# Attention software pipeline: another order of the work inside each slot, on TensorE, ScalarE, VectorE and GpSimd

## What was changed

On TensorE, both projections move ahead of the maxima and logits; the waits that stood inside the projections stand between the other steps, with a weight load that drains the engine. On ScalarE the exponentials, the inverse and the high half of K go ahead of the router's copies. On VectorE the normalised heads and the residual go ahead of the router's small steps. On GpSimd the K sum of RoPE is taken at the end of its own slot and not in the next one. No computation is added or left out, apart from one more of those weight loads.

```diff
@@ -602,12 +602,6 @@
                     to = images(psum[:, BANK_QK[side], :], WIDE)
                     pe.matmul(to, hi, x_hi[odd][:, :, 0:WIDE], start=True, stop=False)
                     pe.matmul(to, hi, x_lo[odd][:, :, 0:WIDE], start=False, stop=False)
-                    if side == K and exists(before(g, j, 3)):
-                        weigh_inputs(*before(g, j, 3))
-                    if side == Q:
-                        halves_done(g, j)
-                        if exists(before(g, j, 1)):
-                            scores_inputs(*before(g, j, 1))
                     pe.matmul(to, lo, x_hi[odd][:, :, 0:WIDE], start=False, stop=True).then_inc(proj_done, 1)
 
                 def values(g, p, odd):
@@ -724,58 +718,53 @@
                         pe.wait_ge(h1_done, g + 2)
                     pe.matmul(psum[:, spread_bank(g, i), 0:T], ones[0:QT, :], weight_diag[:, 4 * i:4 * i + 4, :], start=True, stop=True).then_inc(spread_done, 1)
 
-                def halves_done(g, j):
-                    if exists(before(g, j, 2)):
-                        pe.wait_ge(logits_half, PAIRS * g + j - 1)
-                    if exists(before(g, j, 3)):
-                        pe.wait_ge(weigh_half, PAIRS * g + j - 2)
-
                 def slot(g, j, odd):
                     out_proj = j == 3 and exists(g - 1) and not (known(g) and g > LAST)
                     first, second, third = before(g, j, 1), before(g, j, 2), before(g, j, 3)
                     odd3 = odd if j >= 3 else 1 - odd
                     if out_proj:
                         project_out(g - 1, 0)
+                        project_out(g - 1, 1)
                     if exists(g) and exists(v_item(g, j, odd)):
                         values(*v_item(g, j, odd))
+                    if exists(g):
+                        project(g, j, odd, K)
+                        project(g, j, odd, Q)
                     if out_proj:
-                        project_out(g - 1, 1)
+                        project_out(g - 1, 2)
+                    if j == 0 and exists(g - 2):
+                        centre_h(g - 2)
+                    if exists(third):
+                        weigh_inputs(*third)
                     if exists(second):
                         maxima(*second)
                         logits(*second, 0)
-                    if out_proj:
-                        project_out(g - 1, 2)
-                    if exists(g):
-                        project(g, j, odd, K)
                     else:
-                        if exists(third):
-                            weigh_inputs(*third)
                         pe.ldweights(headrows[:, :], tile_position=(0, 0))
                     if exists(third):
                         weigh(*third, odd3, 0)
                     if j == 1 and exists(g - 3):
                         spread(g - 3, 1)
-                    if exists(g):
-                        project(g, j, odd, Q)
-                    else:
-                        halves_done(g, j)
-                        if exists(first):
-                            scores_inputs(*first)
-                        pe.ldweights(headrows[:, :], tile_position=(0, 0))
+                    if exists(second):
+                        pe.wait_ge(logits_half, PAIRS * g + j - 1)
+                    if exists(first):
+                        scores_inputs(*first)
+                    pe.ldweights(headrows[:, :], tile_position=(0, 0))
                     if exists(first):
                         scores(*first, 0)
                     if exists(second):
                         logits(*second, 1)
                     if exists(third):
+                        pe.wait_ge(weigh_half, PAIRS * g + j - 2)
+                    if exists(first):
+                        pe.wait_ge(scores_half, PAIRS * g + j)
+                    pe.ldweights(headrows[:, :], tile_position=(0, 0))
+                    if exists(third):
                         weigh(*third, odd3, 1)
                     if exists(first):
-                        pe.wait_ge(scores_half, PAIRS * g + j)
-                        pe.ldweights(headrows[:, :], tile_position=(0, 0))
                         scores(*first, 1)
                     if out_proj:
                         project_out(g - 1, 3)
-                    if j == 0 and exists(g - 2):
-                        centre_h(g - 2)
                     if j == 0 and exists(g - 3):
                         spread(g - 3, 0)
                     if j == 1 and exists(g - 2):
@@ -867,18 +856,19 @@
                     nc.scalar.activation(scales[:, bass.ds(g, 1), i * T:i * T + T], psum[:, spread_bank(g, i), 0:T].unsqueeze(1), ACT.Copy).then_inc(scales_done, 1)
 
                 def slot(g, j, odd):
+                    if exists(before(g, j, 3)):
+                        exponent(*before(g, j, 3))
+                    if exists(g - 1):
+                        inverse(g - 1, j)
+                    if exists(before(g, j, 1)):
+                        high_k(*before(g, j, 1))
                     if j == 1 and exists(g - 3):
                         keep_scales(g - 3, 0)
                     if j == 1 and exists(g - 2):
                         square_h(g - 2)
-                    if exists(before(g, j, 3)):
-                        exponent(*before(g, j, 3))
-                    if exists(g - 1):
-                        inverse(g - 1, j)
                     if exists(g) and exists(v_item(g, j, odd)):
                         high_values(*v_item(g, j, odd))
                     if exists(before(g, j, 1)):
-                        high_k(*before(g, j, 1))
                         high_q(*before(g, j, 1))
                     if j == 2 and exists(g - 2):
                         norm3(g - 2)
@@ -973,23 +963,21 @@
                         weights_sum(dve, g - 3)
                     if exists(before(g, j, 3)):
                         low_prob(*before(g, j, 3))
-                    if j == 1 and exists(g - 3):
-                        weights_diag(dve, g - 3, 1, weight_diag)
-                    if weigh_last:
-                        weights_first(dve, g - 3)
-                    if weigh_last:
-                        weights_second(dve, g - 3)
                     if j == 3 and exists(g - 2):
                         dve.wait_ge(router_done, g - 1)
                     if exists(g - 1):
                         normalise(g - 1, j)
+                    if j == 0 and exists(g - 2):
+                        add_residual(g - 2)
+                    if j == 1 and exists(g - 3):
+                        weights_diag(dve, g - 3, 1, weight_diag)
                     if exists(g) and exists(v_item(g, j, odd)):
                         low_values(*v_item(g, j, odd))
                     if exists(g):
                         rope(g, j, K)
-                    if j == 0 and exists(g - 2):
-                        add_residual(g - 2)
                     if weigh_last:
+                        weights_first(dve, g - 3)
+                        weights_second(dve, g - 3)
                         weights_diag(dve, g - 3, 0, weight_diag)
                     if j == 1 and exists(g + 1):
                         low_x(g + 1, 1 - odd)
@@ -1049,10 +1037,11 @@
                     if exists(before(g, j, 2)):
                         negate(*before(g, j, 2))
                     if exists(before(g, j, 1)):
-                        rope_sum(*before(g, j, 1), K)
                         rope_sum(*before(g, j, 1), Q)
                         low_k(*before(g, j, 1))
                         low_q(*before(g, j, 1))
+                    if exists(g):
+                        rope_sum(g, j, K)
 
                 for j in range(PAIRS):
                     slot(0, j)
```

## The program it belongs to

```python
h = tok(x, ...)                                  # patches, LayerNorm, dense: (64, 49, 128)
# attention, on _layernorm(h)
xn = rms_norm(x, gamma)
q, k, v = split(xn @ w_qkv)                      # 8 heads of 64
q, k = apply_rope(q), apply_rope(k)
attn = softmax(einsum('bhnd,bhmd->bhnm', q, k) * d ** -0.5)
out = einsum('bhnm,bhmd->bhnd', attn, v)
h = h + out.reshape(b, n, h * d) @ w_out
# experts, on _layernorm(h)
probs = softmax(x @ Wg)
top_p, _ = top_k(probs, 2)
top_p = top_p / sum(top_p)                       # two weights for each token
for i in range(2):
    out += einsum(gelu((x * top_p[i]) @ W1 + b1), W2) + sum(b2)
```

## The kernel as it stood

| | before |
|---|---|
| median of three runs | 697.98 us |
| profiled execution | 700.58 us |
| its span | 698.7 us |
| mean granted TensorE clock | 0.932 |
| TensorE matmul busy | 630.7 us (90%) |
| VectorE busy | 490.0 us (70%) |
| GpSimd busy | 449.2 us (64%) |
| ScalarE busy | 437.5 us (63%) |

### One profiled run, no edit

The page is one execution under the profiler, slowest core; times in us unless marked ns, Lnnn a source line. Parts: engine busy times, 40 slices in busy tenths (PEclk is TensorE's granted clock), DMA queues, the critical chain, the costliest instruction groups (busy, mean ns, idle before and its releaser), DMA issues. The chain is left out here.

```text
span 698.7 us, 17367 instructions
## 1 busy us (share of the span) xinstructions
PE 630.7 (90%) x5894; PEld 461.9 (66%) x5934; DVE 490.0 (70%) x782; ACT 437.5 (63%) x692; POOL 449.2 (64%) x433
## 2 busy tenths in 40 slices
PE   2799957898988979898987989999999999999997
PEld 1355525665766756665754767788787878787885
DVE  3322225576766555667443999999999999999996
ACT  0065642455565425554435778888888888888885
POOL 0232106667656545756530778898998989898996
PEclk9999966799999778999768999999999999999999
DMA  8878601111111111111100300000000000000000
GB/s 203 231 204 221 176 1 70 49 66 54 62 52 55 48 39 48 59 49 48 49 25 1 120 1 0 13 2 12 0 11 0 11 0 11 0 11 0 2 11 12
DMA packets 19478, 35.47 MB, mean 51 GB/s; under 512 B 3324, under 2 KB 12668, under 8 KB 19420
## 3 DMA queue, kind: packets, MB, share of 16 engines
q1 hardware_dynamic: 18016, 31.65, 15.1%
q10 hardware_dynamic: 1404, 2.98, 1.7%
HBM read 20.17 MB, written 1.61 MB: 31 GB/s over the span
## 5 line engine op out<-in xcount | busy, mean ns | idle before, releaser
L1311 POOL TENSOR_TENSOR hidden<-act_out 128x392 f32<-128x392 f32 x256 | 276.3, 1097 | 57.2 <-ACT act_out L1269 51.4
L1269 ACT ACTIVATE act_out<-scaled,vec 128x784 f32<-128x784 f32 x256 | 237.6, 946 | 47.4 <-POOL hidden L1311 25.1
L1206 DVE TENSOR_TENSOR scaled<-psum,scales 128x784 f32<-128x784 f32 x256 | 243.6, 969 | 14.6 <-PE psum L1142 9.0
L1161 PE MATMUL psum<-hidden,w_sb 128*128 128x392 f32 x384 | 157.0, 491 | 0.0
L1140 PE MATMUL psum<-f_hi,w_hi 128*128 (+1 forms) x256 | 143.9, 562 | 2.7 <-DVE f_lo L1197 2.2
L921 DVE TENSOR_TENSOR term<-psum,const 128x392 f32<-128x392 f32 x128 | 66.2, 560 | 38.2 <-PE psum L611 32.7
L1142 PE MATMUL psum<-f_hi,w_lo 128*128 (+1 forms) x256 | 87.8, 343 | 0.0
L1141 PE MATMUL psum<-f_lo,w_hi 128*128 (+1 forms) x256 | 87.5, 342 | 0.0
L1045 POOL TENSOR_TENSOR neg_max<-row_max,const 128x392 fp32r<-128x392 f32 x32 | 33.6, 1049 | 82.3 <-DVE row_max L933 82.3
L1161 PEld LDWEIGHTS psum<-hidden,w_sb 128*128 128x128 f32 x384 | 70.3, 188 | 0.8
L1140 PEld LDWEIGHTS psum<-f_hi,w_hi 128*128 128x128 f32 x256 | 48.8, 191 | 30.0 <-DVE f_lo L1197 2.3
(11 more groups left out here) (151 smaller groups left out, 1317.1 us busy)
## 6 DMA issues: line engine op xcount, KB each, us to landing
swapped<-term SPq DMA_DIRECT2D x128, 98.0 KB, 2.0
patch<-in_patches SPq DMA_DIRECT2D x28, 367.5 KB, 4.3
shifts<-in_shifted_w SPq DMA_DIRECT2D x4, 600.0 KB, 12.9
scales<-in_w SPq DMA_DIRECT2D x8, 256.0 KB, 4.6
w_sb<-in_w SPq DMA_DIRECT2D x8, 256.0 KB, 7.0
out<-result SPq DMA_DIRECT2D x8, 196.0 KB, 1.9
patch<-in_patches ACTq DMA_DIRECT2D x4, 367.5 KB, 13.2
scales<-in_w_qkv ACTq DMA_DIRECT2D x1, 768.0 KB, 22.9
```

Of the source, the lines that this page charges most:

```text
L1161: pe.matmul(to, w2_sb[:, c, :], hidden[:, c % HIDDEN, :], start=(c == 0), stop=False).then_inc(down_done, 1)
L1206: nc.vector.tensor_tensor(scaled[:, c % DEPTH, :].rearrange("p (i t) -> p i t", i=2), psum[:, c % DEPTH, 0:T].unsqueeze(1).broadcast_to([1 ...
L1269: nc.scalar.activation(act_out[:, c % DEPTH, :], scaled[:, c % DEPTH, :], ACT.Gelu, bias=vec[:, V_B1 + c:V_B1 + c + 1]).then_inc(gelu_done, 1)
L1311: nc.gpsimd.tensor_tensor(hidden[:, c % HIDDEN, :], act_out[:, c % DEPTH, 0:T], act_out[:, c % DEPTH, T:2 * T], ALU.add).then_inc(hidden_d ...
```

## A guess before measuring

Attention, about 300 us of the span, was taken as bound by TensorE plus the gaps in its order. Gains of 15 + 11 less 4 us make 22 us, from 698 to 676 us, range 660 to 692.

## Timing with the edit

The kernel after takes 662.4 us (median of four runs, 660.89 to 665.22); the kernel before, timed beside it, took 699.64 us (691.08 to 707.18). The two medians stand 37 us apart. The forecast was 676 us with a range of 660 to 692. The direction and the range held; the gain, forecast at 22 us, came out 12 to 15 us larger.

The account below looks back on a forecast made before the run.

Parts of the forecast that it names:

- Exponentials ahead of the copies: ScalarE, second slot of a group: both TensorE waits go, 2.5 us in each of six groups, 15 us.
- some 1.6 us is the slot's own router matmuls: Second slot: of the 4.5 us by which it exceeds an ordinary one, 1.6 us is its own router matmuls.
- The clock was part of that term: Second slot, clock 0.70: with the two waits, most of the slow clock behind them goes, within the 2.5 us a group.
- Projections ahead of the maxima: TensorE, each slot: both projections run while the row maximum is taken and negated (1.05 us), gaining 11 us.
- one more drain: TensorE, before the scores: one more drain costs an estimated 0.1 us a slot, 4 us in all.
- 0.35 us in 32 slots: Gaps before the maxima matmul's weights, 0.7 us a slot: half of that survives as gain, 11 us.
- The rival of the forecast: GpSimd: K sum waits for the row swap, delaying next negation and Q sum; slots grow 0.9 us, 716 us; slower 0.06.
- The slots at the loop's jump stay: Loop's end: the slot there, 12.9 us at a clock of 0.57, was said to stay.

## Afterwards

### Why the prediction was right, and which of its terms were too small

**The main cause.** The router's copies stood ahead of the exponentials on ScalarE, in the second of the four slots of each group from group 3 on (a slot handles one pair of heads of one group of 8 images). TensorE waited there 1.0 to 1.25 us for the exponentials, and in four of the five groups its clock fell to half behind that. With the exponentials and the inverse alone taken ahead of them, and everything else as before, the kernel took 675.07 us beside 697.37 us: 22 of the 37 us between the medians, or 21 of 34 us by the ratios (0.9703 and 0.9511). The rest comes with TensorE's new order together with VectorE's: with both added to the exponentials' move, and nothing else, it took 658.96 us, the time of the whole change (662.4 us) within the measurement.

**Exponentials ahead of the copies, forecast at 15 us: right in kind, a third too small.** The forecast took 2.5 us out of the second slot of six groups. In groups 3 to 7 it fell by 3.6 us, from 10.78 to 7.15 us on average, which makes 18 us. The sixth of these slots stands behind the last group, where the pipeline empties; there too the copy stood ahead of the exponential, and the stretch from the last negation to the experts' first matmul fell from 25.5 to 22.0 us, another 3.6 us. The step that was off is "some 1.6 us is the slot's own router matmuls", taken as time that stays: without the wait the second slot is 7.15 us, 0.4 us above an ordinary slot of 6.77 us, so most of the router's matmuls fit in time in which TensorE had been idle.

**The clock was part of that term, as forecast.** The kernel before granted half speed (0.50, which is 1.2 of 2.4 GHz) from about 228 to 238 us, after waits of 1.25 and 0.46 us in the second slot. With the exponentials moved the clock was 1.00 in that slot and in the second slots of the other four groups. With extra matmuls in the gap and the exponentials still late, the clock stayed at 1.00 in the second slots of groups 6 and 7, and they took 8.95 and 9.22 us and not 10.45 and 11.41 us; from there to 7.15 us is the wait itself. So about half of the 3.6 us is clock and half is waiting. This split is rough: it rests on two slots of one execution. In two others the clock fell in spite of the extra matmuls, and the one of group 5 took 10.24 us in the kernel before although its clock was down only in its first 1.4 us, which speaks for a smaller share. The Trainium skill, "TensorE: Matmul & The Clock Gate", Part 1, says that the gate follows how busy the array has been and knows a half and a full rate. The trace agrees on the two rates: the clock was 0.50 in the kernel before from 230 to 238 us, and 1.00 from 240 to 250 us.

**Projections ahead of the maxima, forecast at 11 us, less 4 us for one more drain: 7 us net against 12 to 16 us measured.** The medians, 675.07 and 658.96 us, are 16 us apart, and the ratios to the kernel before (0.9703 and 0.9529) 12 us; VectorE's move, for which the forecast had no term, is in it. The step that was off is "0.35 us in 32 slots". Its 0.7 us a slot was idle time of the weight loads, which overlap the matmuls; the matmuls themselves stood idle only 0.41 us in an ordinary slot (6.80 less 6.39 us). And the gain isn't spread evenly: the term has the right sign, but the 0.35 us is missing in about half of the slots that it was counted in. Between these two kernels the fourth slots of the groups lost 8.0 us in sum (3.1 us of it in group 0) and the second ones 4.6 us, the third 2.2 us and the first 0.5 us. From group 3 on the first and third slots stay at 6.76 us or just above, that at the loop's jump apart. In the third slot of group 4 the trace shows why: the gap ahead of the maxima matmul, which brings the negated row maximum into the logits, closes and a gap of 0.67 us opens ahead of the scores, which wait for Q through GpSimd's negation, K sum and Q sum, one after the other at about 1 us each. That the fourth and second slots gain 0.7 to 0.8 us each, since their output-projection and router matmuls make TensorE's own work the longer chain there, is argued and was not tested. The 0.1 us for each additional drain comes from no row and was not measured by itself. Nor was a kernel run with VectorE's move and the exponentials' but TensorE's old order and the old K steps, so how the 12 to 16 us divide between TensorE and VectorE is open.

**What the forecast did not see: the order on one engine is worth its gain only with that of another.** TensorE's order alone brought nothing that can be seen (697.65 beside 698.75 us), since the copies kept the second slots at 10.58 us and the first slots grew from 6.8 to as much as 9.4 us, waiting for the residual. The forecast gave VectorE's move no term. Taking it out, beside TensorE's order and the exponentials' move, cost 17 to 23 us (681.86 against 658.96 us, or 0.977 against 0.9529 of the kernel before). It is a condition of the new place of the matmul that centres the residual.

**The rival of the forecast, the K sum held back by the row swap, at 716 us: the mechanism exists, at another place.** In the kernel after, GpSimd does wait for the swap (31.9 us in 17 waits), but the negation is needed only behind two projections; TensorE waits 2.4 us for it there, 4 times from 200 to 340 us. With TensorE's old order put back, the negation is needed early (11.5 us of waits in the same stretch), and the kernel takes 713.96 us, slower than before. The K sum is not a gain either: with the K sum and the high half of K both put back the time is the same within the measurement (658.96 beside 662.4 us), while with the K sum alone put back it is 682.88 us, because the high half of K then blocks the values on ScalarE. One step pays for the other.

**The slots at the loop's jump stay, as forecast**: 20.7 us for the two of them before, 18.5 us after, with an idle time of 3.3 us on TensorE for which the trace names no other engine.

### What to carry to other kernels

On an engine that works strictly in order, place a step by what waits for it in this slot: a copy that nobody needs soon, ahead of an exponential that TensorE needs, cost 3.6 us each time, a part of it through the clock. A new order on one engine must be tried together with the orders that feed it; alone it can read as nothing, or as a loss, and leave-one-out runs then show which moves are gains and which are only conditions of others. When a gap closes, look in the trace for where it opens again.

### What the runs showed of the hardware

In the kernel before, the second slots of groups 3, 4, 6 and 7 came in at a granted clock of 1.00, and TensorE idled in them for 1.15 to 1.25 us and, about a microsecond and a half later, for 0.46 to 0.67 us; of the slots' 10.5 to 11.4 us it was busy for 8.6 to 9.5. Behind these waits the clock fell to 0.50 each time, for about 3.4 us in groups 3 and 6 and about 10 us in groups 4 and 7. With the waits gone it fell in none of these slots. With the first idle time cut to 0.54 to 0.64 us by matmuls whose result nobody reads, it fell in two of the four and not in the other two. At half clock the spreading matmul pair took 1.68 us in the kernel before; in the kernel after, at full clock, it took 0.93 us.

TensorE idled 3.0 to 3.7 us at the loop's jump in every order of the slot (3.68 us before, 3.26 us after, 3.03 us with the extra matmuls), and the clock fell behind it each time. The profile names only "issue" for it. What it is wasn't tried.
